# Loads of B from SyncE four steps ahead, loads of C from ScalarE two steps ahead, parts of q and k written and read two steps apart

## The chip, the cores and the metric

The kernel runs on one core of one Trainium2 chip. The metric is the device time of one execution in microseconds (us), lower is better. The engines are TensorE (PE), VectorE (DVE), ScalarE (ACT), GpSimd (POOL) and SyncE (SP), which computes nothing and here issues most transfers. Each works its own list of instructions in order and waits on semaphores; 16 DMA engines carry out the transfers.

## What is computed

One decoder layer over 4 sequences of 512 tokens and 512 channels: attention with 16 heads, a state-space mixer as second branch, and a mixture of 8 experts.

```python
x = x + attn(layernorm(x), w_q, w_k, w_v, w_o)      # 8-bit activations, ternary weights, causal, 16 heads of 32
x = x + ssm(ctx_1024, z=layernorm(x), ...)          # u, delta, B, C come from ctx_1024
x = x + ffn(layernorm(x), ...)                      # top 2 of 8 experts

def step(state, xs):                                # inside ssm, over 512 tokens; state: 512 channels x 16
    d_t, B_t, C_t, u_t = xs
    dA = jnp.exp(d_t[..., None] * A)
    state = state * dA + (d_t * u_t)[..., None] * B_t[:, None, :]
    y_t = jnp.einsum('ben,bn->be', state, C_t)
```

## The kernel before

The kernel has a front (layer norm, quantising, convolution, projections), a main loop, and behind it the output projection, gating, routing and the experts. The change lies in the main loop, with a few lines ahead of it.

**The loop.** It has 16 turns: 4 sequences times 4 groups of 128 channels, which are also 4 heads. A turn has 16 steps (`NST`), one for each state number n. The state-space part of step n: ACT computes dA = exp(delta * A_n) into PSUM (L748), two steps ahead; dBu(n) = du * B_n is computed by DVE for odd n (L1348) and by POOL for even n (L554); DVE scans over the 512 tokens, h(n) (L1365); POOL multiplies, hC(n) = h(n) * C_n (L561); PE adds hC into y three steps later (L999, `accumulate`). h, hC and dBu have four buffers each, and so have B and C.

B_n and C_n are one row of 512 numbers each, needed on all 128 partitions. They lie in DRAM (`bc_rows`) and are loaded by a transfer that repeats the row 128 times, 256 KiB each; `load_B` and `load_C` (L396, L399). SP issues both in `load_turn`, three steps ahead (`AHEAD`): at step n it waits for dBu(n-1), loads B(n+3), waits for hC(n-1), loads C(n+3).

**The attention in the same steps.** Steps 0 to 6: PE computes scores (L1017, L1019, 16 pieces by the table `MAX_STEP`), DVE takes their row maxima (L1384) and splits them in two parts (mhl, L1388, L1389). Step 7: PE transposes mhl (L1085), ACT copies it (mT, L776). Steps 8 to 15 (`AT_STEP`, two pieces a step): PE computes the transposed scores less the maximum (L1031 to L1034), ACT takes the exponential pT (L790), PE multiplies with v (L1044, `values`), and DVE divides by the sum (L1354, L1355).

**q and k of the next turn** are projected by PE at `Q_STEP` 2 and `K_STEP` 5 (`project_qk`, L978), both into one PSUM bank. DVE scales the result (L1371, L1377), ACT makes the f16 high part (L768, L773) and DVE the low part (L1374, L1380), one step later. The two parts share one buffer (`parts`) for q and k. SP writes it to DRAM (L416, `parts_out`) at step `Q_STEP + 1` and `K_STEP + 1`, waits one step later until the write has landed, and reads it back in four transfers that lay the parts out by head (L421, `stack`).

Each engine's order is the order of the code; no scheduler moves anything.

## Time and profile before

| | us |
|---|---|
| median of 3 runs | 1606.54 |
| lowest and highest | 1605.64 and 1610.56 |
| profiled execution | 1596.38 |
| span of its trace | 1594.5 |
| busy PE, POOL, DVE, ACT | 1101.0, 682.0, 929.6, 641.0 |

The span runs from the first to the last instruction of the trace. Busy times are sums over instructions; a matmul whose weights are loaded shows as PE, the load as PEld. The granted clock of PE is given as a share of full speed. A queue (SPq, ACTq) shows issues of DMA, which don't count as busy. An instruction can wait for several things; the profile names what ended its wait. The loop lies between 123.6 and 1102 us.

### The profile page before, as it was taken

What the parts mean: (1) busy time and instruction counts of PE and PEld (TensorE: products, weight loads), DVE (VectorE), ACT (ScalarE), POOL (GpSimd) and SP (SyncE); (2) the same over time, 40 slices, a digit from 0 to 9 for tenths busy, and PEclk for the clock granted to TensorE, in tenths of its full rate; (3) what the DMA queues carried; (4) which work ended last, traced back from release to release, by engine and by line L of the source; (5) the groups of instructions that cost most, each with busy time, mean ns of one, the idle gap of its engine ahead of it and who ended that gap; (6) DMA issues with size and microseconds to landing.
All of it is one profiled execution on the core that took longest, in us unless ns stands there. A gap on an engine that the chain in (4) does not pass through costs nothing.

```text
span 1594.5 us, 25887 instructions
## 1 busy us (share of the span) xinstructions
PE 1101.0 (69%) x6256; PEld 788.3 (49%) x6257; DVE 929.6 (58%) x1589; ACT 641.0 (40%) x1131; POOL 682.0 (43%) x561
## 2 busy tenths in 40 slices
PE   3674967767867868768768767766654029999990
PEld 1232745646645746546646645645434016666650
DVE  5986465475566465564665566575775743433435
ACT  4564444335444334444444444433434642222210
POOL 0006565665666554664664665662000641111110
PEclk8677577667667576677667678667666559999995
DMA  9807977777999966899888889876434232222228
GB/s 348 254 3 147 164 165 146 171 163 158 177 177 160 172 152 143 173 174 152 175 179 155 173 175 160 177 135 191 153 117 135 112 133 79 79 85 86 79 66 322
DMA packets 139781, 245.79 MB, mean 154 GB/s; under 512 B 15552, under 2 KB 40640, under 8 KB 139760
## 3 DMA queue, kind: packets, MB, share of 16 engines
q1 hardware_dynamic: 131776, 222.72, 63.1%
q0 software_dynamic: 5680, 18.65, 3.2%
q10 hardware_dynamic: 2304, 4.20, 0.7%
q8 instruction: 7, 0.11, 0.0%
q14 instruction: 14, 0.11, 0.0%
HBM read 203.49 MB, written 42.02 MB: 154 GB/s over the span
## 4 chain that ended last, share of the span: by engine, by line
PE 33%; issue 21%; DVE 16%; DMA 10%; POOL 10%; ACT 5%; SPq 2%; DVEq 1%; ACTq 1%; POOLq 0%
DMA Bs<-bc_rows 7%; POOL hC L561 6%; PE bank L1044 5%; DVE h L1365 5%; PE bank L1207 5%; PE bank L1189 4%; PE bank L1190 4%; PE bank L999 3%; PE bank L978 2%; DMA k_parts<-parts 1%; DVE mx L1384 1%; DMA o_r<-pair_y 1%; PE bank L1177 1%; ACT vf L758 1%; PE bank L934 1%
## 5 line engine op out<-in xcount | busy, mean ns | idle before, releaser
L561 POOL TENSOR_TENSOR hC<-h,Cs 128x512 f32<-128x512 f32 x256 | 326.6, 1285 | 152.4 <-DVE h L1365 140.6
L748 ACT ACTIVATE bank<-delta,negA 128x512 f32 x256 | 176.8, 691 | 343.2 <-DVE h L1365 343.0
L1365 DVE TENSOR_TENSOR_SCAN h<-bank,dBu 128x512 f32<-128x512 f32 x256 | 306.2, 1211 | 0.0
L1044 PEld LDWEIGHTS bank<-vf,pT 128*128 128x128 f32 x1280 | 245.0, 269 | 67.0 <-ACT pT L790 31.9
L1044 PE MATMUL bank<-vf,pT 128*128 128x33 f32 x1280 | 246.2, 335 | 39.6 <-ACT pT L790 38.8
L554 POOL TENSOR_TENSOR dBu<-du,Bs 128x512 f32<-128x512 f32 x128 | 162.4, 1269 | 232.4 <-DMA Bs<-bc_rows 226.0
L999 PE MATMUL bank<-identF,hC 128*128 128x128 f32 x1024 | 213.3, 349 | 0.9 <-POOL hC L561 0.9
L1348 DVE TENSOR_TENSOR dBu<-bank,Bs 128x512 f32<-128x512 f32 x128 | 88.0, 687 | 196.5 <-DMA Bs<-bc_rows 188.4
L790 ACT ACTIVATE pT<-bank,cqk 128x512 f32<-128x512 f32 (+3 forms) x256 | 130.4, 523 | 163.3 <-PE bank L1034 124.4
L999 PEld LDWEIGHTS bank<-identF,hC 128*128 128x128 f32 x1024 | 166.4, 199 | 11.2 <-issue 7.5
L1017 PE MATMUL bank<-k_st,q_st 128*128 x256 | 84.2, 361 | 87.0 <-DVE mx L1384 45.1
L1384 DVE TENSOR_REDUCE mx<-bank 128x1 f32<-128x128 f32 (+3 forms) x256 | 112.7, 483 | 50.8 <-PE bank L1019 50.8
L1189 PE MATMUL bank<-wg,e_xT 128*128 x468 | 140.8, 314 | 0.0
L1190 PE MATMUL bank<-wu,e_xT 128*128 x468 | 140.8, 314 | 0.0
L614 POOL DMA_INDIRECT pair_y<-e_y,ids x39 | 37.2, 955 | 222.0 <-DVE e_y L1588 222.0
L1031 PE MATMUL bank<-q_st,k_st 128*128 x256 | 104.9, 410 | 17.8 <-ACT mT L776 17.8
L1034 PE MATMUL bank<-mT,shift 128*128 128x512 bf16 (+3 forms) x256 | 105.4, 412 | 0.0
L1017 PEld LDWEIGHTS bank<-k_st,q_st 128*128 x256 | 29.0, 113 | 127.6 <-issue 120.2
L1207 PE MATMUL bank<-wd,e_aT 128*128 (+1 forms) x351 | 82.2, 379 | 1.3 <-DVE e_aT L1582 1.3
L978 PE MATMUL bank<-xqT,wT 128*128 (+1 forms) x136 | 48.5, 496 | 45.8 <-ACT sp_ab L706 45.8
L1577 DVE SCALAR_TENSOR_TENSOR e_a<-bank,e_s 128x352 f32<-128x352 f32 x39 | 20.5, 525 | 99.2 <-ACT e_s L895 99.2
L1354 DVE RECIPROCAL rden<-bank 128x4 f32<-128x4 f32 x64 | 11.1, 174 | 107.4 <-PE bank L1044 107.4
(226 smaller groups left out, 1819.4 us busy)
## 6 DMA issues: line engine op xcount, KB each, us to landing
Bs<-bc_rows SPq DMA_DIRECT2D x256, 256.0 KB, 6.8
Cs<-bc_rows SPq DMA_DIRECT2D x256, 256.0 KB, 6.1
slots_x<-zeros SPq DMA_DIRECT2D x1, 10023.0 KB, 38.0
e_x<-slots_x SPq DMA_DIRECT2D x39, 257.0 KB, 3.2
q_st<-q_parts SPq DMA_DIRECT2D x64, 128.0 KB, 4.4
k_st<-k_parts SPq DMA_DIRECT2D x64, 128.0 KB, 2.9
o_r<-pair_y SPq DMA_DIRECT2D x16, 512.0 KB, 10.2
wg<-in_wg_t SPq DMA_DIRECT2D x8, 704.0 KB, 9.4
```

Source lines behind the costliest of these rows:

```text
L554: nc.gpsimd.tensor_tensor(dBu[:, n % NDB], du[:, c], Bs[n % NBB][:], ALU.mult).then_inc(dBu_pool, 1)
L561: nc.gpsimd.tensor_tensor(hC[:, n % NHC], h[:, n % NH], Cs[n % NCC][:], ALU.mult).then_inc(hC_done, 1)
L748: nc.scalar.activation(ps_dA[(n + 2) % NDA][:], delta[:, nx % 2], ACT.Exp, scale=negA[:, nx % NG, (n + 2) % NST:(n + 2) % NST + 1]).then_i ...
L790: nc.scalar.activation(pT[:, i % NPT, 0:w], ps_sc[i % 2][:, 0:w], ACT.Exp, scale=cqk[:, 0:1]).then_inc(exp_done, 1)
L999: last = mm(ps_y[:, t * P:(t + 1) * P], hC[:, n % NHC, t * P:(t + 1) * P], identF[:], start=n == 0 and t == 0, stop=n == NST - 1, is_trans ...
L1017: mm(ps_max[m % 3][:, 0:w], q_st[:, it % 2, hh, qt * P:(qt + 1) * P], k_st[:, it % 2, hh, 0:w], start=True, stop=False, skip_group_check=True)
L1044: last = mm(ps_o[hh % 2][:, qt * (HD + 1):(qt + 1) * (HD + 1)], pT[:, i % NPT, (qt - kt) * P:(qt - kt + 1) * P], vf[:, kt, hh], start=kt = ...
L1189: mm(bank[1 + c][:, 0:FI], xs, wg16[:, e, part, k], start=first, stop=final)
L1190: last = mm(bank[3 + c][:, 0:FI], xs, wu16[:, e, part, k], start=first, stop=final)
L1207: last = mm(bank[6 + c][:], a, wd16[0:w, e, part, f], start=f == 0 and n_term == 0, stop=f == FK - 1 and n_term == 2)
L1365: v.tensor_tensor_scan(h[:, n % NH], ps_dA[n % NDA][:], dBu[:, n % NDB], 0.0, ALU.mult, ALU.add).then_inc(scan_done, 1)
L1384: v.tensor_reduce(mx[:, qt, hh:hh + 1], ps_max[m % 3][:, 0:(qt + 1) * P], AX, ALU.max).then_inc(max_done, 1)
```

## The change

B and C are taken apart. SP loads B alone, four steps ahead: at step n it waits for dBu(n) and loads B(n+4) into the same buffer. ACT loads C, two steps ahead (`C_AHEAD`): at step n, ahead of its exponential, it waits for hC(n-2) and issues C(n+2) through its own queue. `K_STEP` becomes 6; SP writes q's parts at step 5 and reads them at 7, writes k's at 9 and reads them at 11 (`PARTS_OUT`, `PARTS_IN`). PE does the scores of a step ahead of the projection of q or k in it.

```diff
--- before.py
+++ after.py
@@ -61,7 +61,9 @@
 
 MAX_STEP = [[0, 1], [2, 3, 4], [5, 6], [7, 8], [9, 10], [11, 12], [13, 14, 15]] + [[]] * 9
 AT_STEP = [[i for i in range(16) if 8 + i // 2 == n] for n in range(NST)]
-DT_STEP, Q_STEP, K_STEP = 0, 2, 5
+DT_STEP, Q_STEP, K_STEP = 0, 2, 6
+PARTS_OUT = {5: 0, 9: 1}
+PARTS_IN = {7: 0, 11: 1}
 HEAD_STEP = [11, 13, 14, NST]
 
 DVE_DBU = [1, 3, 5, 7, 9, 11, 13, 15]
@@ -73,7 +75,7 @@
 
 NDA, NDB, NBB, NCC, NH, NHC, NPT = 2, 4, 4, 4, 4, 4, 3
 Q_PARTS, K_PARTS = (0, 0, 1, 1), (0, 1, 0, 1)
-AHEAD = 3
+AHEAD, C_AHEAD = 3, 2
 
 
 class Chain:
@@ -405,6 +407,7 @@
                     sp.wait_ge(d_rows[0], 16)
                     for n in range(AHEAD):
                         load_B(n, 0)
+                    for n in range(C_AHEAD):
                         load_C(n, 0)
             sp.wait_ge(d_rows[1], 16 * (NB - 1))
 
@@ -429,36 +432,37 @@
             stack(q_st[:, 0], Q_PARTS, q_parts, d_q)
             stack(k_st[:, 0], K_PARTS, k_parts, d_k)
 
-            def load_turn(it, steps):
-                for n in steps:
-                    k = n + AHEAD
-                    b = (it + k // NST) // NG
-                    wait_dBu(sp, it, k - NBB)
-                    load_B(k % NST, b)
-                    sp.wait_ge(hC_done, it * NST + k + 1)
-                    load_C(k % NST, b)
-                    if n == Q_STEP + 1:
+            load_B(AHEAD, 0)
+
+            def load_turn(it, last):
+                for n in range(NST):
+                    if not (last and n + NBB >= NST):
+                        wait_dBu(sp, it, n)
+                        load_B((n + NBB) % NST, (it + (n + NBB) // NST) // NG)
+                    if PARTS_OUT.get(n) == 0:
                         sp.wait_ge(q_lo, it + 2)
                         sp.wait_ge(d_q, it * 64 + 64)
                         parts_out(q_parts, parts)
-                    if len(steps) < NST:
+                    if last:
                         continue
-                    if n == Q_STEP + 2:
+                    if PARTS_IN.get(n) == 0:
                         sp.wait_ge(d_parts, it * 32 + 48)
                         apart(sp, sp_steps)
                         stack(q_st[:, (it + 1) % 2], Q_PARTS, q_parts, d_q)
-                    if n == K_STEP + 1:
+                    if PARTS_OUT.get(n) == 1:
                         sp.wait_ge(k_lo, it + 2)
                         sp.wait_ge(d_k, it * 64 + 64)
                         parts_out(k_parts, parts)
-                    if n == K_STEP + 2:
+                    if PARTS_IN.get(n) == 1:
                         sp.wait_ge(d_parts, it * 32 + 64)
                         apart(sp, sp_steps)
                         stack(k_st[:, (it + 1) % 2], K_PARTS, k_parts, d_k)
 
             with sp.Fori(0, TURNS - 1) as it:
-                load_turn(it, range(NST))
-            load_turn(TURNS - 1, range(NST - AHEAD))
+                load_turn(it, False)
+            load_turn(TURNS - 1, True)
+            for k in range(C_AHEAD):
+                sp.wait_ge(d_C[k], (TURNS * (NST // NCC) + 1) * 16)
             sp.wait_ge(d_parts, TURNS * 32 + 16)
 
             sp.wait_ge(main_done, 4)
@@ -722,6 +726,8 @@
             for part in range(4):
                 softplus_mid(0, 1, 0, part)
             take_xd(NB - 1)
+            act.wait_ge(d_rows[0], 16)
+            act.wait_ge(d_rows[1], 16 * (NB - 1))
             act.wait_ge(d_zero, 16)
             act.wait_ge(vf_ones, 1)
             act.wait_ge(q_ev, 1)
@@ -742,6 +748,13 @@
                     if n == NST - 2:
 
                         act.wait_ge(dt_done, it + 2)
+                    k = n + C_AHEAD
+                    act.wait_ge(hC_done, it * NST + k + 1)
+                    if k == NCC - 1:
+                        act.wait_ge(d_parts, it * 32 + 32)
+                    apart(act, act_steps)
+                    act.dma_start(Cs[k % NCC][:], bc_rows[NST + k % NST:NST + k % NST + 1, bass.ds((it + k // NST) % TURNS // NG * S, S)]
+                                  .broadcast_to([P, S])).then_inc(d_C[k % NCC], 16)
                     act.wait_ge(scan_done, it * NST + n + 2 - NDA + 1 + NDB)
                     nx = it if n < NST - 2 else it + 1
                     apart(act, act_steps)
@@ -1069,6 +1082,8 @@
                         pe.wait_ge(dtw_ev, it + 1)
                         mm(ps_misc[:], dt_wc[:], xd[:, bass.ds((it + 1) % TURNS // NG * S, S)],
                            start=True, stop=True).then_inc(dt_ps, 1)
+                    for m in MAX_STEP[n]:
+                        scores(m)
                     if n == Q_STEP:
                         pe.wait_ge(dt_abs, it + 2)
                         pe.wait_ge(dt_relu, it + 2)
@@ -1076,8 +1091,6 @@
                     if n == K_STEP:
                         pe.wait_ge(q_ev, it + 2)
                         project_qk(1, ps_misc[:], (it + 1) % TURNS, k_ps)
-                    for m in MAX_STEP[n]:
-                        scores(m)
                     if n == MT_STEP:
                         pe.wait_ge(mhl_done, it + 1)
                         pe.wait_ge(k_ev, it + 2)
```

SP before, from the load of C(9) over k's parts to the first transfer of k's stack (Bs0 to Bs3 are the buffers):

```order
L399 ISA [waits hC_done]
L399 DMA Cs1_99<-bc_rows 128x512
L416 DMA k_parts<-parts_80 128x1024 [waits d_k,k_lo]
L352 REGISTER_ALU
L396 ISA [waits dBu_pool]
L396 DMA Bs2_104<-bc_rows 128x512
L438 REGISTER_ALU
L399 ISA [waits hC_done]
L399 DMA Cs2_100<-bc_rows 128x512
L455 REGISTER_ALU
L421 REGISTER_ALU [waits d_parts]
L421 DMA k_st_77<-k_parts 32x4x512
```

SP after, from the load of B(12) over k's parts to the first transfer of the stack:

```order
L398 DMA Bs0_102<-bc_rows 128x512
L398 ISA [waits dBu_dve]
L398 DMA Bs1_103<-bc_rows 128x512
L419 DMA k_parts<-parts_80 128x1024 [waits d_k,k_lo]
L354 REGISTER_ALU
L398 ISA [waits dBu_pool]
L398 DMA Bs2_104<-bc_rows 128x512
L398 ISA [waits dBu_dve]
L398 DMA Bs3_52<-bc_rows 128x512
L457 REGISTER_ALU
L424 REGISTER_ALU [waits d_parts]
L424 DMA k_st_77<-k_parts 32x4x512
```

No load of C and no wait for hC_done is left; between the write (L416, now L419) and the wait for d_parts stand two loads of B, where one of B and one of C stood.

ACT before, step 1, from its exponential (bank7) to the start of step 2:

```order
L748 ISA [waits scan_done]
L748 ACTIVATE bank7<-delta_49,negA_107 128x512
L704 REGISTER_ALU
L705 ISA [waits dt_ps]
L705 ISA
L705 ACTIVATE du_50<-bank0,par_106 128x512
L706 ACTIVATE sp_ab_58<-bank0,par_106 128x512
L745 REGISTER_ALU
L748 ISA [waits scan_done]
L748 ACTIVATE bank6<-delta_49,negA_107 128x512
```

ACT after, the same step:

```order
L754 ISA [waits hC_done]
L756 ISA [waits d_parts]
L756 DMA Cs3_101<-bc_rows 128x512
L758 REGISTER_ALU
L761 ISA [waits scan_done]
L761 ACTIVATE bank7<-delta_49,negA_107 128x512
L708 REGISTER_ALU
L709 ISA [waits dt_ps]
L709 ISA
L709 ACTIVATE du_50<-bank0,par_106 128x512
L710 ACTIVATE sp_ab_58<-bank0,par_106 128x512
L756 ISA [waits hC_done]
```

Ahead of the exponential (L748, now L761) stand the wait for hC_done and the load of C(3); the wait for d_parts is there once a turn, since Cs3 lies over the buffer of k's first parts.

PE before, step 5, with k's projection (xqT, wT) after the add of hC(2) and ahead of the scores:

```order
L999 MATMUL bank4<-identF_91,hC_53 128x128 [waits hC_done]
L999 MATMUL bank4<-identF_91,hC_53 128x128 x3
L978 ISA [waits q_ev]
L978 MATMUL bank0<-xqT_64,wT_85 128x512
L978 ISA
L978 MATMUL bank0<-xqT_64,wT_85 128x512
L978 ISA
L978 MATMUL bank0<-xqT_64,wT_85 128x512
L978 ISA
L978 MATMUL bank0<-xqT_64,wT_85 128x512
L1015 REGISTER_ALU
L1017 ISA [waits max_done]
```

PE after, from the last score of step 6 on:

```order
L1028 REGISTER_ALU
L1030 ISA [waits max_done]
L1030 MATMUL bank1<-k_st_77,q_st_55 128x512
L1032 MATMUL bank1<-maskQ_93,identB_92 128x128
L991 ISA [waits q_ev]
L991 MATMUL bank0<-xqT_64,wT_85 128x512
L991 ISA
L991 MATMUL bank0<-xqT_64,wT_85 128x512
L991 ISA
L991 MATMUL bank0<-xqT_64,wT_85 128x512
L991 ISA
L991 MATMUL bank0<-xqT_64,wT_85 128x512
```

k's projection now follows scores 13 to 15, one step later, and stands just ahead of the add of hC(4).

## Rows read from the trace of the kernel before

**Rows 1.** Windows, fifteen turns: busy us (count) by engine, granted clock, DMA share, GB/s.

```profile
195.70:1102.00 906.30, 659.32 (x3880) 508.97 (x3877) 540.81 (x821) 393.33 (x722) 542.16 (x434) 0.70 0.83 163
```

**Rows 2.** Page, the chain that ended last, by line.

```profile
DMA Bs<-bc_rows 7%; POOL hC L561 6%; PE bank L1044 5%; DVE h L1365 5%; PE bank L1207 5%; PE bank L1189 4%; PE bank L1190 4%; PE bank L999 3%; PE bank L978 2%; DMA k_parts<-parts 1%; DVE mx L1384 1%; DMA o_r<-pair_y 1%; PE bank L1177 1%; ACT vf L758 1%; PE bank L934 1%
```

**Rows 3.** Waits: who waited for whom, us in total, times, longest.

```profile
ACT bank L748 <- DVE h L1365: 343.0, 192, 5.7
...
DVE dBu L1348 <- DMA Bs<-bc_rows: 188.4, 57, 7.1
...
PE bank L1085 <- DVE mhl L1389: 72.3, 16, 7.2
...
PE bank L1044 <- ACT pT L790: 38.8, 35, 2.8
```

**Rows 4.** Windows of one first half and two second halves of turns.

```profile
622.70:650.60 27.90, 16.08 (x92) 10.15 (x90) 21.17 (x35) 12.32 (x22) 16.89 (x14) 0.72 0.66 140
712.20:743.90 31.70, 28.02 (x169) 23.49 (x169) 11.79 (x20) 13.98 (x27) 17.66 (x15) 0.71 0.92 156
832.10:860.10 28.00, 27.23 (x168) 23.52 (x169) 11.67 (x18) 14.07 (x26) 16.16 (x14) 0.68 0.90 167
```

**Rows 5.** Timeline of DVE in one turn: start, us, instruction, [idle before, releaser].

```profile
643.67 0.69 DVE L1348 TENSOR_TENSOR dBu<-bank,Bs 128x512 f32<-128x512 f32 x1
...
647.83 1.22 DVE L1365 TENSOR_TENSOR_SCAN h<-bank,dBu 128x512 f32<-128x512 f32 x1
651.71 0.69 DVE L1348 TENSOR_TENSOR dBu<-bank,Bs 128x512 f32<-128x512 f32 x1 [2.66 <-DMA Bs<-bc_rows]
...
661.12 0.69 DVE L1348 TENSOR_TENSOR dBu<-bank,Bs 128x512 f32<-128x512 f32 x1 [6.47 <-DMA Bs<-bc_rows]
```

**Rows 6.** Timeline of PE in the same turn.

```profile
632.61 1.89 PE L978 MATMUL bank<-xqT,wT 128*128 x4 [2.70 <-ACT sp_ab L706]
...
655.08 1.92 PE L1044 MATMUL bank<-vf,pT 128*128 128x33 f32 x8 [2.50 <-ACT pT L790]
...
664.49 1.92 PE L1044 MATMUL bank<-vf,pT 128*128 128x33 f32 x8 [0.93 <-ACT pT L790]
...
672.81 1.07 PE L1044 MATMUL bank<-vf,pT 128*128 128x33 f32 x8
...
677.63 1.07 PE L1044 MATMUL bank<-vf,pT 128*128 128x33 f32 x8 [0.33 <-ACT pT L790]
```

**Rows 7.** Timeline of ACT in the same turn.

```profile
653.74 0.69 ACT L748 ACTIVATE bank<-delta,negA 128x512 f32 x1 [3.28 <-DVE h L1365]
654.36 1.14 ACT L790 ACTIVATE pT<-bank,cqk 128x512 f32<-128x512 f32 x2
```

**Rows 8.** Windows of two stretches of PE work: clock and DMA behind the engines.

```profile
655.10:664.50 9.40, 8.47 (x41) 7.26 (x41) 3.01 (x4) 3.18 (x7) 3.72 (x3) 0.50 0.92 180
...
672.80:677.60 4.80, 4.50 (x41) 3.98 (x40) 2.40 (x6) 3.48 (x7) 2.23 (x3) 1.00 0.85 175
```

**Rows 9.** Timeline of SP's queue in the same turn.

```profile
646.10 0.33 SPq L416 DMA_DIRECT2D k_parts<-parts  x1
...
654.61 1.77 SPq L421 DMA_DIRECT2D k_st<-k_parts  x4
656.57 0.37 SPq L396 DMA_DIRECT2D Bs<-bc_rows  x1
```

**Rows 10.** DMA issues: kind, queue, count, KB each, median us to landing.

```profile
Bs<-bc_rows SPq DMA_DIRECT2D x256, 256.0 KB, 6.8
...
k_parts<-parts SPq DMA_DIRECT2D x16, 256.0 KB, 6.6
```

**Rows 11.** Tile out: durations in ns, min/median/max, first and last start.

```profile
L915 ACTq DMA_DIRECT2D out<-o_o x16: 337/338/383, 1567.5 to 1592.0; - x16
```

**Rows 12.** Timeline of POOL in the same turn.

```profile
649.21 1.26 POOL L561 TENSOR_TENSOR hC<-h,Cs 128x512 f32<-128x512 f32 x1
```

**Rows 13.** Windows of a stretch ahead of the loop.

```profile
67.00:70.00 3.00, 1.82 (x12) 1.03 (x12) 2.86 (x8) 1.20 (x2) 0.00 (x0) 0.50 1.01 180
```

## The prediction

> **What bounds the kernel now.** I read the page's chain first, then the waits of each engine, and then one turn of the main loop (622.7 to 682.3 us) on the timelines of the engines. Fifteen of the sixteen turns take 906.3 us, 60.4 us each, and no engine is busy throughout: PE 659.3, POOL 542.2, DVE 540.8, ACT 393.3 us [rows 1]. In the chain the tile Bs has 7% [rows 2], which is 0.07 x 1594.5 = 112 us, and the list of waits says that DVE stood 188.4 us waiting for B in 57 places [rows 3]. A reader is tempted to take one of these as the prize. The next rows say why not.
>
> A turn has two halves. In the first (steps 0 to 7) DVE scans, takes the row maxima and converts q and k; in the example it is busy 21.17 of 27.90 us. In the second (steps 8 to 15) PE does the transposed scores and the products with v: one second half of 31.70 us has PE busy 28.02 and DVE 11.79 us [rows 4]. DVE's waits for B lie almost all in the second half: 2.66 us before 651.71, 6.47 us before 661.12 [rows 5]. During the longer one (654.7 to 661.1) PE had work: it idled 2.50 us before 655.08 and 0.93 us before 664.49, and its rows between these two carry no idle time [rows 6]. So the scan is late, but PE, which decides when the turn ends, mostly has work queued. What a late B costs PE is the time for which PE waits for the exponentials pT: over the whole trace 38.8 us in 35 places [rows 3]. The link is ACT's order: the exponential for the next scan (L748) stands ahead of those for PE (L790), and it waits for the scan that waits for B. It ran at 653.74, after the dBu of 651.71 and scan 8, and two pT followed at 654.36 [rows 5, 7].
>
> A second half of 28.00 us has PE busy 27.23 us, against 28.02 of 31.70 us [rows 4]: equal work, and the difference is gaps. The clock matters as much as any wait. The products of four scores and their neighbours took from 655.08 to 664.49, 9.41 us, at a granted clock of 0.50, and from 672.81 to 677.63, 4.82 us, at 1.00 (1.2 and 2.4 GHz) [rows 6, 8].
>
> Why is B late? SP issues B and C in turn, and each C waits for a product of POOL. And k's stack stood behind the write of k's parts: the write was issued at 646.10, the stack at 654.61, and B(11) only at 656.57 [rows 9]. Loads of B take 6.8 us to land at the median, the write of k's parts 6.6 [rows 10].
>
> **The change part by part.** *B without C before it.* B(n+4) now waits only for dBu(n), which frees its buffer. B(11) could be issued after dBu(7), at 643.67 + 0.69 = 644.4 [rows 5], 12 us sooner than now, and 12 us is more than the 6.8 us that it needs. The waits for B in the second half go, and with them most gaps of PE. What is late next is scan 8: scan 7 started at 647.83 [rows 5]; 1.2 us later comes k's low part (0.6 us), then dBu (0.6) and scan 8 (1.2), so that the exponential starts at about 651.5 and pT at 652.2 instead of 654.36. That leaves 0.4 us of the 2.50 us gap; over all turns I keep 0.5 us each. Gain: 38.8 - 16 x 0.5 = 31 us. Bounds: nothing (the B's are late again) and 38.8, or more if the loads' rate is the only limit (below).
>
> *Parts two steps apart.* SP no longer stands between a write and the read behind it. Here that stand was 8.5 us, 646.10 to 654.61 [rows 9]; it is the cause of the same gaps and counted with them.
>
> *C issued by ACT.* ACT gets 256 issues of DMA. Its queue shows that instruction only at the end of the kernel, at 338 ns [rows 11]: 256 x 0.34 = 87 us. Most of it lies beside a wait: ACT stood idle for the scan before 192 of the 256 L748, for 343 us [rows 3], and the new issue stands just ahead of that wait. The other 64 cost 64 x 0.34 = 22 us of ACT, in second halves, where ACT is busy 13.98 of 31.70 us [rows 4]. I take 3 us, between 0 and 22. The new wait, for hC(n-2), stands ahead of everything that ACT does in a step, the pT that PE waits for among it. hC(6) was done at 649.21 + 1.26 = 650.5, and the exponential of step 8 ran at 653.74 [rows 7, 12]; at its new time, 651.5, 1 us is to spare. Since scan n+2 has that same product as its own condition (four buffers of h), the wait costs little as long as C is on time. C(n+2) is issued ahead of scan n's exponential and needed behind scan n+2, two to three steps; at 27.90 / 8 = 3.5 us a step that is 7 to 10 us against the 6.8 us that a load of the same size needs [rows 4, 10]. This is the thinnest margin.
>
> *k at step 6, scores before the projections.* For q, PE fills a wait with two scores that DVE doesn't miss: nothing. The k projection now stands behind scores 13 to 15, and DVE needs it right after scan 6. Score 15 waits for the maximum of score 12; from there DVE has one dBu and one scan, 1.8 us, while PE does a score and four matmuls, of which q's took 1.89 us at 632.61 at the half clock [rows 6] and would take half of that at the full one. DVE waits 0 to 0.7 us: 0.3 x 16 = 5 us lost. Against it k's low part (0.6 us of DVE) moves behind mhl, for which PE waits 72.3 us in all, 4.5 us a turn [rows 3]; but the pT behind it still waits for scan 8, which comes no sooner. I count 4 us gained, between 0 and 0.6 x 16 = 10.
>
> Sum: 31 - 3 - 5 + 4 = 27 us. The profiled execution took 1596.4 us (span 1594.5 and 1.9 around it), so 1569 us for it. The median of the runs, 1606.5, lies 10.1 us above it; the forecast is 1606.5 - 27 = 1579.
>
> *A floor from the DMA engines.* From 67.0 to 70.0, with only loads of B and C in SP's queue, the DMA engines were busy 1.01 and moved 180 GB/s [rows 13]. A turn moves 32 x 256 KiB and 1.5 MiB of parts, 9.96 MB; at 180 GB/s it can't be shorter than 55.3 us. From 60.4 us that leaves 5.1 us a turn, 82 us in all, whatever the order of the issues. My 27 us bring a turn to 58.7 us, 94% of that rate.
>
> The Trainium skill (DMA: Bandwidth & Descriptors, section "Issuing engines are not separate DMA queues") says that transfers issued from several engines run on the same 16 DMA engines, and only the time of issuing is saved. By it C's own queue adds no rate and the sum above stays; if it did add rate, the floor would fall. No trace here shows both queues loaded at once.
>
> **The rivals.** *The floor is reached (A).* With B four ahead the loop runs as fast as the transfers come, and a PE without gaps has the full clock for a larger share of the turn. For: the DMA engines are busy 0.83 over the loop and no engine over 73% [rows 1]. Against: in a second half without gaps PE still has 27.23 us of work, at a mean clock of 0.68 [rows 4]. The floor itself gives 1606.5 - 82 = 1525; between it and the forecast, at 57 us a turn, the gain is 3.5 x 16 = 56 us: 1550, the number I give A.
>
> *Nothing changes (B).* Issued sooner, B's still land late: the stacks of q at step 7 and of k at step 11 (512 KiB each, 2.9 us at 180 GB/s) stand in SP's queue ahead of the next B, and the k projection takes its 5 us. For: the rate is near its cap. Against: the bursts of now come from SP's stop, and a B has 12 us. 1606.
>
> *C on ACT's path (C), slower.* The place is steps 8 to 15. ACT issues C ahead of each step's exponentials, and PE waits for those. If all 8 issues of a second half come out on PE's path, they cost 8 x 0.34 x 16 = 43 us, more than the gaps give: 1606.5 - 31 + 43 + 5 - 4 = 1620. It decides from where a step of PE leaves ACT less than 0.34 us: at the half clock a step takes 4.7 us and ACT needs 0.69 + 1.14 = 1.8 us and a part of its issues, at the full clock 2.4 us [rows 6, 7], which is just enough. Against it: ACT is busy less than half of a second half.
>
> *The change isn't what it says:* B(n+4) could be held by dBu(n) as long as by hC(n-1) now. But DVE's dBu(7), at 643.67, came before scan 7, and hC(6) only after 649.21 [rows 5, 12]. Out.
>
> **How the numbers follow.** Forecast 0.55, A 0.20, B 0.10, C 0.15. Runs of this kernel tell a change from none at about 0.3%, 4.8 us. Faster: the forecast and A, 0.75; same: B, 0.10; slower: C, 0.15. The forecast's own range is 1565 (all gaps, mhl's 10 us, no wait for k) to 1598 (ACT's 22 us uncovered). The range over the cases takes in A's 1550 with some of what lies below, and half of C: 1545 to 1612.
>
> **What would show it.** Right: DVE's waits for B fall from 188.4 us to below 50 and PE's for pT to about 10; second halves come to 28 to 29 us with PE busy 27 to 28; DVE waits 5 us in all before k's conversion (L1377 of before), and ACT's waits for the scan shrink by about the 87 us of issue. Wrong: POOL or ACT waiting over 20 us for C or hC (C); waits for B above 100 us (B); turns under 57.5 us with the DMA engines busy 0.9 or more (A). The sum holds the loop's mean granted clock at 0.70 [rows 1]; if that moves by more than 0.03, the terms are right only by accident.

## The result, and the profile after

The changed kernel took 1541.63 us (median of 4 runs, 1536.02 to 1548.12) against 1606.09 (1598.16 to 1610.56) for the kernel before: the ratio is 0.9605, with an interval of 0.9552 to 0.9659. Timed twice more beside other kernels (E8, E15), it gave 0.9735 and 0.9699. The three average 0.968, a gain of 51 us. I forecast 27 us, and the first median lies below my range; the other two (1554.8 and 1553.4) lie inside it, at about twice the gain that I forecast. Medians here are of all runs of a kernel, ratios of its fast runs alone.

The profiled execution took 1548.12 us (span 1546.3), 48.3 us less than that of before. The chain of the work that ended last, page after, by engine and by line:

```profile
PE 41%; DVE 22%; issue 16%; DMA 9%; ACT 5%; POOL 2%; ACTq 1%; DVEq 1%; SPq 1%; POOLq 0%
PE bank L1057 9%; DVE h L1378 6%; DMA Cs<-bc_rows 6%; PE bank L1220 5%; PE bank L1202 5%; PE bank L1203 5%; PE bank L1012 4%; DVE mx L1397 4%; PE bank L991 2%; PE bank L1044 2%; DVE dBu L1361 2%; PE bank L1047 1%; DMA o_r<-pair_y 1%; POOL hC L565 1%; ACT pT L803 1%
```

The 7% of B [rows 2] are gone, and C, which was in no place of that line, has 6%, 93 us. The waits of after (total us, times, longest):

```profile
ACT bank L761 <- DVE h L1378: 272.2, 163, 8.2
POOL hC L565 <- DMA Cs<-bc_rows: 97.4, 46, 3.4
PE bank L1098 <- DVE mhl L1402: 58.8, 16, 4.3
PE bank L1012 <- POOL hC L565: 20.0, 14, 3.3
PE bank L1057 <- ACT pT L803: 13.7, 33, 0.5
```

Against [rows 3]: DVE waits for B no longer at all (188.4), POOL's waits for B fell from 226.0 to 10.1 us, PE's waits for the exponentials fell from 38.8 to 13.7 us, those for mhl from 72.3 to 58.8, and ACT's for the scan by 71 us. New are POOL's 97.4 us for C, and behind them PE's 20.0 us for hC.

Where the time went is best read by halves of turns. I cut 14 turns (the second to the fifteenth) where the projection of v begins and where the first transposed score begins. Windows of the first halves, before and then after: the first row gives the stretch, its length, busy us (count) of PE, PEld, DVE, ACT and POOL, the granted clock, the DMA share and GB/s; the last row sums all 14.

```profile
195.70:226.20 30.50, 14.80 (x93) 9.08 (x91) 25.39 (x38) 12.32 (x22) 19.19 (x17) 0.77 0.76 158
...
sum 408.00, PE 220.80 PEld 136.64 DVE 328.16 ACT 172.43 POOL 259.38; mean PE 15.77 PEld 9.76 DVE 23.44 ACT 12.32 POOL 18.53
```

```profile
191.50:219.70 28.20, 18.06 (x91) 10.49 (x90) 23.21 (x36) 12.37 (x22) 19.15 (x16) 0.75 0.81 166
...
sum 398.30, PE 239.86 PEld 140.50 DVE 319.27 ACT 172.09 POOL 261.62; mean PE 17.13 PEld 10.04 DVE 22.80 ACT 12.29 POOL 18.69
```

The second halves of before, and then of after:

```profile
286.70:319.50 32.80, 27.76 (x169) 23.94 (x170) 12.23 (x19) 13.55 (x26) 17.93 (x15) 0.71 0.71 160
...
524.00:560.30 36.30, 35.02 (x168) 30.41 (x169) 12.71 (x20) 13.87 (x26) 19.53 (x16) 0.50 0.91 168
...
949.40:977.10 27.70, 23.61 (x168) 20.21 (x169) 11.31 (x18) 13.74 (x26) 16.07 (x13) 0.82 0.95 174
...
sum 437.40, PE 398.17 PEld 341.62 DVE 170.56 ACT 193.68 POOL 248.81; mean PE 28.44 PEld 24.40 DVE 12.18 ACT 13.83 POOL 17.77
```

```profile
336.00:364.60 28.60, 27.19 (x164) 23.58 (x167) 12.15 (x17) 14.26 (x27) 17.79 (x15) 0.66 0.73 196
...
504.70:534.50 29.80, 24.17 (x165) 20.73 (x168) 14.20 (x21) 14.11 (x27) 18.55 (x16) 0.79 0.86 190
...
795.30:820.20 24.90, 23.12 (x164) 20.05 (x167) 12.14 (x17) 14.05 (x27) 17.71 (x15) 0.78 0.85 217
...
sum 399.60, PE 357.20 PEld 308.11 DVE 181.72 ACT 198.15 POOL 248.31; mean PE 25.51 PEld 22.01 DVE 12.98 ACT 14.15 POOL 17.74
```

First halves went from 29.1 to 28.5 us and second halves from 31.2 to 28.5: 9.7 + 37.8 = 47.5 us over 14 turns, all of the difference.

The averages mislead, though. PE is idle as long as before in a second half (31.2 - 28.4 = 2.8 us, and 28.5 - 25.5 = 3.0), as if no gap had gone. The halves fall into three classes by mean granted clock. Number of halves, mean length and mean idle time of PE in each:

| second halves | 0.62 or less | 0.64 to 0.75 | 0.76 or more |
|---|---|---|---|
| before | 3: 34.7, idle 2.0 | 10: 30.6, idle 2.9 | 1: 27.7, idle 4.1 |
| after | 1: 31.9, idle 1.3 | 5: 28.7, idle 1.5 | 8: 28.0, idle 4.2 |
| E1, loads alone | 2: 31.6, idle 0.8 | 8: 28.6, idle 1.5 | 4: 27.6, idle 3.5 |
| E2, parts alone | 5: 33.0, idle 2.2 | 9: 31.2, idle 4.0 | 0 |
| E10, C three ahead | 0 | 14: 28.8, idle 1.4 | 0 |
| E12, quarter loads | 1: 31.9, idle 0.8 | 4: 28.4, idle 1.0 | 9: 24.9, idle 1.4 |

In the middle class the half lost 1.8 us (30.56 to 28.74), 1.4 of it idle time of PE. Eight halves of after then ran at a higher clock, with PE busy 3.4 us less, and won only 0.7 us more: there PE idles 4.2 us. The one half of before at the high clock, 27.7 us, was no longer than these. What PE waits for is in the chain of one of them (changed kernel, 504 to 534 us, shares by line):

```profile
by line: DMA Cs<-bc_rows 39.6%; PE bank L1057 20.1%; PE bank L1012 9.2%; issue 6.6%; POOL hC L565 4.2%; ACT pT L803 4.2%; PE bank L1044 4.1%; DVE h L1378 3.8%; PE bank L1047 2.7%; DVE parts L1393 2.1%; DVE dBu L1361 2.0%; PE bank L1046 1.8%
```

The 39.6% are a single load of C, 11.9 us from 520.6 on. In the chain of 337 to 364 us, a half at 0.66, C doesn't appear, and PE's lines have it. The other halves agree: on PE's timeline 18.9 us of its waits for hC lie in the eight halves at the high clock and 0.4 us in the six others. So a late C counts where PE has the high clock.

### The profile page after: what moved, and what is told of

Read it like the earlier page. It is cut to its first block, busy times and chain, and to the rows that moved or that the text cites. A ratio compares the mean times of both kernels' runs of the same rounds, so it can differ in the third digit from the quotient of the medians.

```text
span 1546.3 us, 25873 instructions
## 1 busy us (share of the span) xinstructions
PE 1077.1 (70%) x6203; PEld 758.4 (49%) x6257; DVE 927.6 (60%) x1589; ACT 645.9 (42%) x1131; POOL 683.9 (44%) x561
## 4 chain that ended last, share of the span: by engine, by line
PE 41%; DVE 22%; issue 16%; DMA 9%; ACT 5%; POOL 2%; ACTq 1%; DVEq 1%; SPq 1%; POOLq 0%
PE bank L1057 9%; DVE h L1378 6%; DMA Cs<-bc_rows 6%; PE bank L1220 5%; PE bank L1202 5%; PE bank L1203 5%; PE bank L1012 4%; DVE mx L1397 4%; PE bank L991 2%; PE bank L1044 2%; DVE dBu L1361 2%; PE bank L1047 1%; DMA o_r<-pair_y 1%; POOL hC L565 1%; ACT pT L803 1%
## 5 line engine op out<-in xcount | busy, mean ns | idle before, releaser
L565 POOL TENSOR_TENSOR hC<-h,Cs 128x512 f32<-128x512 f32 x256 | 330.6, 1295 | 319.5 <-DVE h L1378 180.7
L761 ACT ACTIVATE bank<-delta,negA 128x512 f32 x256 | 177.1, 692 | 306.3 <-DVE h L1378 272.2
L1057 PEld LDWEIGHTS bank<-vf,pT 128*128 128x128 f32 x1280 | 224.6, 249 | 42.2 <-ACT pT L803 18.1
L1057 PE MATMUL bank<-vf,pT 128*128 128x33 f32 x1280 | 227.9, 318 | 21.2 <-ACT pT L803 13.7
L1012 PE MATMUL bank<-identF,hC 128*128 128x128 f32 x1024 | 202.1, 334 | 20.0 <-POOL hC L565 20.0
L1012 PEld LDWEIGHTS bank<-identF,hC 128*128 128x128 f32 x1024 | 157.0, 187 | 37.3 <-POOL hC L565 22.5
L558 POOL TENSOR_TENSOR dBu<-du,Bs 128x512 f32<-128x512 f32 x128 | 162.4, 1269 | 14.7 <-DMA Bs<-bc_rows 10.1
L1030 PE MATMUL bank<-k_st,q_st 128*128 x256 | 89.4, 375 | 105.1 <-DVE mx L1397 74.4
L1044 PE MATMUL bank<-q_st,k_st 128*128 x256 | 100.1, 391 | 18.1 <-ACT mT L789 18.1
L1030 PEld LDWEIGHTS bank<-k_st,q_st 128*128 x256 | 28.5, 111 | 153.7 <-issue 150.9
L1047 PE MATMUL bank<-mT,shift 128*128 128x384 bf16 (+3 forms) x224 | 84.3, 376 | 0.0
L1190 PE MATMUL bank<-identF,e_x 128*128 128x128 f32 x156 | 24.4, 280 | 67.5 <-issue 66.0
```

The lines of the kernel that those rows point to most:

```text
L558: nc.gpsimd.tensor_tensor(dBu[:, n % NDB], du[:, c], Bs[n % NBB][:], ALU.mult).then_inc(dBu_pool, 1)
L565: nc.gpsimd.tensor_tensor(hC[:, n % NHC], h[:, n % NH], Cs[n % NCC][:], ALU.mult).then_inc(hC_done, 1)
L761: nc.scalar.activation(ps_dA[(n + 2) % NDA][:], delta[:, nx % 2], ACT.Exp, scale=negA[:, nx % NG, (n + 2) % NST:(n + 2) % NST + 1]).then_i ...
L1012: last = mm(ps_y[:, t * P:(t + 1) * P], hC[:, n % NHC, t * P:(t + 1) * P], identF[:], start=n == 0 and t == 0, stop=n == NST - 1, is_trans ...
L1044: mm(ps_sc[i % 2][:, 0:w], k_st[:, it % 2, hh, kt * P:(kt + 1) * P], q_st[:, it % 2, hh, kt * P:S], start=True, stop=False, skip_group_che ...
L1057: last = mm(ps_o[hh % 2][:, qt * (HD + 1):(qt + 1) * (HD + 1)], pT[:, i % NPT, (qt - kt) * P:(qt - kt + 1) * P], vf[:, kt, hh], start=kt = ...
```

## The experiments

**Which part of the change does it?** E1 keeps the new loads and takes the rest back; E2 has the parts, k at step 6 and the scores ahead, with before's loads.

```diff
 E1, against the changed kernel
-DT_STEP, Q_STEP, K_STEP = 0, 2, 6
-PARTS_OUT = {5: 0, 9: 1}
-PARTS_IN = {7: 0, 11: 1}
+DT_STEP, Q_STEP, K_STEP = 0, 2, 5
+PARTS_OUT = {3: 0, 6: 1}
+PARTS_IN = {4: 0, 7: 1}
 ... (scores behind the projections)
```

> Only the loads are changed: B four steps ahead by SP, C two steps ahead by ACT. k's projection stays at step 5 ahead of its scores, parts are written and read one step apart as before. Theory L (the loads carry the gain, by ending PE's waits behind a late B): ratio to before 0.965 to 0.975, second halves with a granted clock of about 0.72. Theory K (k's projection at step 6 shortens PE's idle stretch ahead of the second half, and that brings the clock back sooner): ratio 0.98 to 0.99, second halves at about 0.67 as before and about 29 us long.

> Only the parts are changed: k's projection at step 6, scores ahead of projections, parts written and read two steps apart. B and C are loaded by SP three ahead as before. Theory L: ratio 0.99 to 1.00, waits for B stay above 120 us. Theory K: ratio 0.97 to 0.98 and second halves with a clock of 0.72 or more although B is still late.

E1: 1570.85 us, ratio 0.9791 [0.9722, 0.986]. E2: 1602.77, ratio 0.9987 [0.9932, 1.0042], nothing that can be told. The product of the two is 0.978; the whole change has 0.968. So about 16 us seem to come only when both are made, but the two intervals alone are 11 and 9 us wide to each side. The profiled halves say it better. Over the 14 turns the first halves changed by +11.4 us in E1, -4.1 in E2 and -9.7 in the whole change: 17.0 us come only with both. The second halves changed by -35.5, +8.5 and -37.8 us: 10.8 more, and there the clock differs too.

By halves, E1 gains in the second (28.7 us a turn, 28.6 at the middle clock, as the whole change has) and loses in the first (30.0 against 29.1). E2 leaves B late (waits of E2):

```profile
POOL dBu L556 <- DMA Bs<-bc_rows: 183.6, 59, 7.1
DVE dBu L1350 <- DMA Bs<-bc_rows: 141.9, 47, 5.8
```

What E1 loses in the first half stands in DVE's groups of 195 to 1020 us (count, busy us, mean ns of one, idle before); before, then E1, then the whole change:

```profile
L1380 DVE TENSOR_TENSOR parts<-pT,parts 128x512 f16<-128x512 f32 x14 | 17.2, 1226 | 0.0
L1389 DVE TENSOR_TENSOR mhl<-mx,mhl 128x16 bf16<-128x16 f32 x14 | 10.4, 742 | 0.5
L1388 DVE CAST mhl<-mx 128x16 bf16<-128x16 f32 x14 | 4.6, 329 | 0.5
```

```profile
L1393 DVE TENSOR_TENSOR parts<-pT,parts 128x512 f16<-128x512 f32 x14 | 17.8, 1274 | 0.0
L1402 DVE TENSOR_TENSOR mhl<-mx,mhl 128x16 bf16<-128x16 f32 x14 | 16.6, 1185 | 0.5
L1401 DVE CAST mhl<-mx 128x16 bf16<-128x16 f32 x14 | 14.7, 1050 | 0.5
```

```profile
L1402 DVE TENSOR_TENSOR mhl<-mx,mhl 128x16 bf16<-128x16 f32 x15 | 17.4, 1162 | 0.5
L1401 DVE CAST mhl<-mx 128x16 bf16<-128x16 f32 x15 | 11.6, 771 | 0.5
L1390 DVE TENSOR_TENSOR pT<-bank,scale_row 128x512 f32<-128x512 f32 x15 | 10.1, 671 | 4.1 <-PE bank L991 4.1
L1393 DVE TENSOR_TENSOR parts<-pT,parts 128x512 f16<-128x512 f32 x15 | 10.2, 683 | 0.0
```

Ahead of mhl stood k's low part, the cast and the subtraction: 1.23 + 0.33 + 0.74 = 2.30 us before. With B on time they are 1.27 + 1.05 + 1.19 = 3.51 us. With k at step 6 the low part is behind mhl, and 0.77 + 1.16 = 1.93 us are left. In E2 the cast and the subtraction have 0.64 + 1.16 = 1.80 us. So moving k is worth 0.5 us a turn where B is late and 1.6 where it is on time (by the lengths of the first halves 0.3 and 1.5); the difference, 1.1 x 14 = 15 us, is most of the 17.0 us.

**Is it POOL that holds DVE?** The slow casts of 16 columns ran while POOL worked. DVE and then POOL in the same turn of the changed kernel (start, us, instruction, idle before):

```profile
445.57 1.22 DVE L1401 CAST mhl<-mx 128x16 bf16<-128x16 f32 x1
446.82 1.19 DVE L1402 TENSOR_TENSOR mhl<-mx,mhl 128x16 bf16<-128x16 f32 x1
```

```profile
445.49 1.26 POOL L558 TENSOR_TENSOR dBu<-du,Bs 128x512 f32<-128x512 f32 x1 [0.22 <-POOL sp_ab L541]
446.71 1.26 POOL L565 TENSOR_TENSOR hC<-h,Cs 128x512 f32<-128x512 f32 x1
```

Each ends with the POOL instruction beside it. E5 moves the five products by which POOL prepares the next turn's delta to steps at which DVE has no mhl to make; E6 does the same to E1.

```diff
 E5, against the changed kernel
-DELTA_STEP = [4, 5, 6, 7, 8]
+DELTA_STEP = [8, 9, 10, 11, 12]
```

> The changed kernel with POOL's five products of the next turn's delta moved from steps 4 to 8 to steps 8 to 12 (DELTA_STEP). Theory P (DVE's operations with two inputs in SBUF, and its cast, stand until POOL's current operation ends; POOL is busy when DVE splits the maxima at step 6, which costs cast and subtraction 0.77 and 1.16 us instead of 0.18 each): both fall towards 0.18 us, first halves are 0.8 to 1.5 us a turn shorter, 13 to 24 us in all, ratio to before 0.945 to 0.953. Rival (the two are slow for a reason of their own, or POOL's other products take the place): no change, 0.960, or slower if POOL is now late in the second half.

> The kernel with the loads alone (e1) and the same move of POOL's five products. Theory P says that e1 missed part of the gain since POOL, no longer held by a late B, was busy at DVE's conversions: k's low part 1.27, cast 1.05, subtraction 1.19 us a turn. With POOL free they come near 0.67, 0.18 and 0.18: up to 2.5 us a turn, ratio to before 0.955 to 0.965 instead of 0.979. Rival (the parts' two steps carry the interaction, by SP's stops): stays at 0.975 to 0.98.

> The changed kernel again, unchanged, on the same chip as e5, for a comparison of the two. Every theory expects the ratio 0.960.

E5: 1539.91 us, 0.9653 [0.9611, 0.9695]; on the same chip the changed kernel again (E8) 1554.8, 0.9735 [0.9687, 0.9783]. E6: 1566.88, 0.9832 [0.9761, 0.9903]. The durations of the two instructions in E5 (minimum, median, maximum in ns):

```profile
L1401 DVE CAST mhl<-mx x16: 174/175/1193, 160.5 to 1001.6; 128x16 bf16<-128x16 f32 x16
L1402 DVE TENSOR_TENSOR mhl<-mx,mhl x16: 174/175/176, 160.7 to 1001.9; 128x16 bf16<-128x16 f32 x16
```

175 ns instead of 874 and 1184 at the median: the stand was POOL's doing. PE's wait for mhl, 58.8 us in the changed kernel, fell by 22.7 us, 1.4 a turn:

```profile
PE bank L1098 <- DVE mhl L1402: 36.1, 16, 3.3
```

First halves came to 27.0 us (28.5): the collision cost them 1.5 us a turn, 24 us in all. Second halves came to 29.0 (28.5); POOL's five products are there now, though that these are the reason was not shown. Every run of E5 is faster than every run of E8, and by the two ratios 13 us are won.

E6 missed what I expected of it, 0.955 to 0.965. The cast and the subtraction fell to 175 ns there too and first halves from 30.0 to 27.8 us, but second halves rose from E1's 28.7 to 30.6 us, with DVE waiting 82.4 us for B again. Why B is late there stays open; moving the five products is no gain in every version.

The Trainium skill (SBUF — State Buffer, section "Who interferes with whom") says that a DVE instruction with two inputs in SBUF contends with a GpSimd instruction that reads SBUF, that a cast can, where it runs in a mode that uses both ports, and that one with at most a single input there, outside those modes, doesn't. The trace agrees: the subtraction took from 0.18 to 1.19 us, the cast from 0.17 to 1.24, and DVE's dBu, with one input in PSUM, took 0.66 to 0.69 us in all its 128 places.

**Do two queues matter?** E3 has C issued by SP behind each B, with the same distance of two steps, and nothing on ACT.

```diff
 E3, against the changed kernel (and ACT's issue taken out)
+                    k = n + C_AHEAD
+                    if not (last and k >= NST):
+                        sp.wait_ge(hC_done, it * NST + k + 1)
+                        load_C(k % NST, (it + k // NST) // NG)
```

> The changed kernel, but C(n+2) is issued by SP, behind its wait for hC(n-2), instead of by ACT. If the queue of ACT matters (two rings share the DMA engines, and ACT issues without SP's stops): 1% to 3% slower than the changed kernel, ratio to before 0.97 to 0.99. If only the distance matters: the ratio of the changed kernel, 0.96, or a little better since ACT is freed of 87 us of issue.

1541.4 us, 0.9623 [0.9555, 0.9691]: no different from the change (0.9605 to 0.9735), within some 11 us either way. So neither the cost of ACT's 256 issues nor a gain from its own queue can be told from the times. The trace does show a difference: with SP issuing C, POOL stands 36.9 us for it, where it stood 97.4 us in the changed kernel (and 41.5 us for B, where it stood 10.1). The ten second halves at the high clock have 26.9 us, where the changed kernel's eight have 28.0.

What counts is the order: B no longer waits behind a C that isn't due. SP's stand for hC, before and then in E3, with POOL's for C in E3 last:

```profile
SPq L399 <- POOL hC L561: 447.6, 145, 8.5
SPq L401 <- POOL hC L567: 65.3, 85, 1.6
POOL hC L567 <- DMA Cs<-bc_rows: 36.9, 24, 3.3
```

**Do k's step and the gap of the parts act apart?** E13 keeps k at step 6 and sets the read one step behind the write; E14 sets k to step 5, behind which the scores follow as in E1, with the read two steps behind the write.

```diff
 E13, against the changed kernel
-PARTS_OUT = {5: 0, 9: 1}
-PARTS_IN = {7: 0, 11: 1}
+PARTS_OUT = {3: 0, 7: 1}
+PARTS_IN = {4: 0, 8: 1}
 E14, against E1
-PARTS_OUT = {3: 0, 6: 1}
-PARTS_IN = {4: 0, 7: 1}
+PARTS_OUT = {3: 0, 7: 1}
+PARTS_IN = {5: 0, 9: 1}
```

> The changed kernel with the parts written and read one step apart as before (q written at step 3 and read at 4, k at 7 and 8); k's projection stays at step 6 and the scores ahead of it. Theory P (the parts half of the change earns its gain because k's low part leaves the stretch ahead of mhl, where POOL blocks DVE): first halves as the changed kernel's, 28.5 us; the wait of SP costs little since B is four ahead: ratio to before 0.96 to 0.972. Rival (SP's stop between write and read is what the parts half cures): first halves 28.5 but second halves above 29.5, waits for B back above 60 us, ratio 0.975 or more.

> The loads alone (e1, k's projection at step 5 ahead of its scores) with the parts written and read two steps apart (q at 3 and 5, k at 7 and 9). Theory P: first halves stay at 29.9 us as in e1, ratio 0.972 to 0.98. Rival: first or second halves as in the changed kernel, ratio 0.96 to 0.967.

> The changed kernel, unchanged, beside e16 and the two others. Ratio to before 0.96 to 0.975. First halves 28.5 us as in both its profiles so far; whether the second halves are 28.5 or 29.9 us goes with their granted clock, and work over clock plus idle time gives their length.

E13: 1587.97 us, 0.9908 [0.9863, 0.9954]; E14: 1564.04, 0.976 [0.9682, 0.9838]; beside them the changed kernel (E15) 1553.39, 0.9699 [0.9634, 0.9763]. First halves: E13 28.8 us, E14 29.9, the changed kernel 28.5; so k's step, with the scores ahead of it, gives the first half. Second halves: E13 30.9, E14 28.3. In E13 B is late again (waits of E13, SP's queue last):

```profile
POOL dBu L558 <- DMA Bs<-bc_rows: 91.5, 30, 5.6
DVE dBu L1361 <- DMA Bs<-bc_rows: 49.9, 26, 4.0
SPq L110 <- DMA k_parts<-parts: 85.5, 15, 7.2
SPq L419 <- DVE parts L1393: 71.9, 15, 5.6
```

SP stands 71.9 us for k's low part and 85.5 us for its write to land (q's: 78.3 and 45.2), and each B behind it is issued later. In the changed kernel the only such wait above 2 us is that for k's write, 47.0 us. Which of the stands makes B late was not taken apart: E1 has 92.9 us for k's write and 77.9 for q's low part, and its second halves have 28.7 us. With k at step 5 the wider gap is worth little (E14 against E1: 0.976 and 0.979).

**Is the rest a limit of the transfers?** E7 (loads of before) and E12 (loads of the change) load a quarter of each B and C in the loop; the rest of each buffer keeps old values, so y isn't the reference's. The engines' instructions in the loop stay; two or three full loads ahead of the loop fill the buffers first.

```diff
 E12; E7 likewise
-            def load_B(n, b):
-                sp.dma_start(Bs[n % NBB][:], bc_rows[n:n + 1, bass.ds(b * S, S)].broadcast_to([P, S])).then_inc(d_B[n % NBB], 16)
+            def load_B(n, b, w=P):
+                sp.dma_start(Bs[n % NBB][:, 0:w], bc_rows[n:n + 1, bass.ds(b * S, w)].broadcast_to([P, w])).then_inc(d_B[n % NBB], 16)
 ... (C likewise, and the loads ahead of the loop)
```

> The kernel before, with every load of B and C inside the loop cut to 128 of 512 columns (the rest of the buffers keeps old values, so y is not the reference's); all orders and waits stay. If a late B is what the loads change cures: the loads land in 3 to 4 us, DVE's waits for B fall from 188 to below 40 us, ratio 0.965 to 0.98 like the loads alone. If the distance or SP's order is the thing: waits for B stay above 100 us and the ratio above 0.985.

> The changed kernel with every load of B and C in the loop cut to 128 of 512 columns (the rest of the buffers keeps old values, so y is not the reference's). If loads still cost time after the change: the second halves fall from 28.5 to below 27 us, ratio 0.93 to 0.95. If the change has hidden them: 0.96 as the changed kernel.

E7: 1544.7 us, 0.9667 [0.9604, 0.973]. E12: 1529.33, 0.958 [0.9512, 0.9648]. Before, smaller loads win 3.3%; after the change about 1% is left (0.958 against a mean of 0.968), which is no more than the spread of the change's own three values.

E7 is also the kernel before with B on time, and it has the collision on DVE in the same way:

```profile
L1391 DVE CAST mhl<-mx x16: 937/941/1203, 158.8 to 1008.9; 128x16 bf16<-128x16 f32 x16
L1392 DVE TENSOR_TENSOR mhl<-mx,mhl x16: 1184/1186/1189, 160.0 to 1009.8; 128x16 bf16<-128x16 f32 x16
```

Its first halves are longer than before's, 30.4 against 29.1 us, as E1's are (30.0). Second halves of E12:

```profile
948.30:973.30 25.00, 23.59 (x167) 20.24 (x168) 12.21 (x18) 14.01 (x26) 17.65 (x15) 0.78 0.28 73
sum 369.60, PE 352.16 PEld 302.10 DVE 169.93 ACT 197.18 POOL 252.94; mean PE 25.15 PEld 21.58 DVE 12.14 ACT 14.08 POOL 18.07
```

At the high clock PE now idles 1.4 us instead of 4.2, and the halves have 24.9 us instead of 28.0. Part is lost again in the first halves (29.2 against 28.5).

**Would an earlier C do it, then?** E10 loads C three steps ahead (`C_AHEAD` 3), E11 is E5 with the same.

> The changed kernel with C loaded three steps ahead instead of two (C_AHEAD 3, ACT waits for hC(n-1)). Theory: POOL's 97 us of waiting for C, and PE's 20 us for hC behind it, are what is late next; both fall below half, ratio to before 0.950 to 0.957. Rival: ACT now waits for a product of POOL one step younger, in its own path to the exponentials: no gain or 0.96 to 0.98.

> The changed kernel with both: POOL's products of delta at steps 8 to 12 and C three ahead. If the two effects add: first halves 27.0 us, second halves 28.0 us, ratio to before 0.94 to 0.955, the fastest of all. If POOL is the bound of the second half then: second halves at 29 us or more and a ratio of 0.96.

E10: 1568.7 us, 0.9832 [0.9757, 0.9906]; E11: 1564.58, 0.9798 [0.9745, 0.985]. Both are slower than the changed kernel (0.9605 to 0.9735), each compared through before, and the two gains that I hoped for don't add (E11's first halves 27.6 us, second 30.4). The waits of E10:

```profile
POOL hC L565 <- PE bank L1012: 97.9, 49, 2.5
ACT bank L761 <- POOL hC L565: 84.8, 67, 2.7
```

ACT now stands for hC, since it issues C(n+3) only behind hC(n-1), and its exponentials stand behind the issue: 84.8 us, where the two-step version has 13.6. All 14 second halves are alike:

```profile
226.90:255.70 28.80, 27.72 (x166) 23.80 (x167) 12.26 (x18) 14.20 (x26) 17.70 (x15) 0.65 0.87 193
...
981.60:1010.20 28.60, 27.52 (x166) 23.61 (x167) 12.22 (x18) 14.20 (x26) 17.75 (x15) 0.66 0.97 189
sum 403.50, PE 383.55 PEld 328.39 DVE 168.38 ACT 199.14 POOL 252.21; mean PE 27.40 PEld 23.46 DVE 12.03 ACT 14.22 POOL 18.02
```

PE has the smallest idle time of any version with full loads (1.4 us) and never the high clock. First halves have 29.2 us (28.5); that ACT's wait is what lengthens them is likely and was not shown.

**Can idle matmuls win the clock?** An idle matmul is one whose result nothing reads. E4 puts 16 of them into the changed kernel at step 7, where PE waits for mhl; E9 puts 8 into before at step 8, where PE waits for the first pT.

```diff
 E4, against the changed kernel; E9 puts range(8) into before, ahead of values(0)
+                        pe.wait_ge(k_ev, it + 2)
+                        for _ in range(16):
+                            mm(ps_misc[:, 256:512], identB[:], wT_f[:, 0:256], start=True, stop=True,
+                               skip_group_check=True)
                         pe.wait_ge(mhl_done, it + 1)
-                        pe.wait_ge(k_ev, it + 2)
```

> The changed kernel with 16 extra matmuls of 256 columns a turn, whose result nobody reads, at step 7 while PE waits for mhl: 1.7 us at the full clock, 3.4 at the half, in a wait of some 4 us. If the idle stretch of PE ahead of the second half sets when the clock returns: second halves get a higher granted clock than 0.72 and the kernel is 0.5% to 3% faster than the changed one, ratio to before 0.93 to 0.955. If the clock follows something else: 0.96 unchanged or slightly slower.

> The kernel before with 8 extra matmuls of 256 columns a turn, whose result nobody reads, at step 8 between the second transposed score and the first product with v, where PE stands 1 to 2.5 us for the first pT; 0.9 us at the full clock, 1.7 at the half. B stays late. Theory G (PE idle at the start of the second half keeps the clock low for longer, and the loads gained by ending that idle time): second halves get a granted clock above the 0.66 of before, towards 0.70, and the kernel is 0.5% to 2% faster though it does more work. Rival (the clock follows the load of the whole turn, or chance): clock 0.66 and a ratio of 1.00 to 1.01.

E4: 1550.39 us, 0.970 [0.9617, 0.9784]; E9: 1603.58, 1.0027 [0.9983, 1.007]. The mean granted clock rose, in E4's first halves from 0.76 to 0.83, in E9's second from 0.66 to 0.70, and no time was won. Second halves of E4 have 28.2 us (28.5 in the change), those of E9 31.5 (31.2 before), where the idle matmuls are among PE's work.

**The best version.** E5 was run again as E16, beside E15:

> The changed kernel with POOL's products of delta at steps 8 to 12 (e5 again), for the comparison with the changed kernel on one chip. First halves 27.0 us; total 0.5% to 1% below the changed kernel if the second halves don't give it back, equal if they do (PE idles 0.5 us more a turn there).

1537.75 us, 0.9618 [0.956, 0.9676]. Against the changed kernel of the same chip it is 0.992 both times (0.9653 to 0.9735, 0.9618 to 0.9699). The intervals against before overlap, but in both pairs every run of it is faster than every run of the changed kernel. It has the change's loads and parts, and POOL's delta at steps 8 to 12.

## Why the prediction missed

The sum was 31 - 3 - 5 + 4 = 27 us for 16 turns, 24 us for the 14 turns cut above. These gained 47.5 us, and the whole profiled execution 48.3. Point by point, over the 14 turns:

- *B without C before it, 31 us (27 for 14 turns): the mechanism is right, its size can't be told apart from the clock's.* Waits of DVE for B went, and PE's for pT fell by 25 us (31 expected). With after's lengths by class and before's counts, a second half would have (3 x 31.9 + 10 x 28.74 + 28.0) / 14 = 29.4 us, down from 31.2: 26 us. With before's lengths and after's counts it would have (34.7 + 5 x 30.56 + 8 x 27.7) / 14 = 29.2 us, so that 28 us go to the clock and 10 to B. E10 speaks for the first: its second halves have the mean clock of before's, 0.66, and are 2.4 us shorter, 34 us. I took SP's stand between write and read, 8.5 us, as a cause of the late B. In it SP issued a B and a C, and in all it stood 33.8 us for the write of k's parts to land and 447.6 us for hC; E2, with the wider gap alone, left B late.
- *ACT's issues, 3 us: nothing that E3 can tell.* The cover was what I named: ACT's waits for the scan shrank by 71 us (87 expected).
- *C on time: put at nothing, and missed.* The thinnest margin didn't hold: POOL waited 97.4 us for C, above my sign of 20 us for rival C, and PE 20.0 us for hC behind it. This went against the gain and can't explain why it was larger.
- *The wait for k, 5 us: it is there.* DVE waits 4.1 us for the projection (the row of L1390 above).
- *The first halves: k's low part, 4 us, was mis-sized, and this is the first failed step.* I priced it at 0.6 us on DVE. In the turn that I read it took 0.67 us at 645.40, and the cast behind it 0.18; over all turns of before it is another matter (minimum, median, maximum in ns):

```profile
L1380 DVE TENSOR_TENSOR parts<-pT,parts x16: 667/1591/1755, 154.9 to 1063.3; 128x512 f16<-128x512 f32 x16
```

  The mean is 1.23 us, because POOL worked beside it (in E6, with POOL's products moved, it took 0.66 to 0.67 us in all 16 turns), and with B on time POOL works there more often, on the cast and the subtraction too. I never asked what a POOL without waits would collide with. The loads alone made first halves 0.8 us a turn longer (E1), which I had put at nothing, and k's step with them made the same halves 1.5 us shorter. Net, first halves gained 9.7 us, where my two terms gave 4 - 5 = -1: 11 us missing. Of the 9.7 us, the three instructions ahead of mhl are 0.37 x 14 = 5 us and DVE's waits for B in first halves, which I had left out, another 4.9; k's wait takes 4 away, and some 4 us stay without a name.
- *The clock held at 0.70: the second failed step.* I had said that the terms hold only if the loop's mean clock stays within 0.03 of 0.70 [rows 1]. It came to 0.74:

```profile
191.80:1018.90 827.10, 613.71 (x3660) 458.70 (x3704) 524.85 (x792) 382.55 (x694) 528.55 (x422) 0.74 0.82 174
```

  Second halves went from 0.66 to 0.73, and by the two weighings above this is worth 12 to 28 us. Their 28.5 us hit my 28 to 29 by luck: I had PE busy 27 to 28 us in them, and it was busy 25.5 and idle 3.0. In E15, the same kernel again, the clock's part is 3.5 us by the first weighing.

So the second halves gained 38 us, from B on time and the clock, and the first halves 10, together the 47.5 where my terms gave 24. The further distance to the first median is the spread between runs: 0.9605 to 0.9735 for one kernel.

Of the rivals, *the floor* (A, 1550) had the size right and the reason wrong. Turns came to 57.0 us, under its 57.5, but the DMA engines were busy 0.82 of the loop and not 0.9. It took 180 GB/s as a cap [rows 13], and second halves moved up to 217 GB/s; E3, with one queue:

```profile
787.90:812.90 25.00, 23.23 (x165) 20.11 (x168) 12.42 (x18) 13.48 (x26) 17.37 (x15) 0.78 0.95 227
```

*Nothing changes* (B) is what E2 does, and nearly what E13 does; its reason, SP's stand for k, is real in E13. *C on ACT's path* (C), slower, didn't come about at two steps, though its sign did (POOL's waits for C). At three steps, in E10, ACT's path does suffer, from a wait for hC and not from the price of the issue.

What stays open is why the clock is high in one half and not in the next of the same kernel. Fewer gaps don't settle it: E10 has the fewest of all versions with full loads and stays at 0.66, E12 has as few and 9 halves at the high clock, and in E9 a filled gap raised it without a gain. The runs show only that the changed kernel has more such halves. Its mean clock over a whole execution was 0.746 to 0.773 in all 16 runs, and 0.716 to 0.748 in the 58 of before that were timed beside the experiments; but E2 had 0.733 to 0.756 in before's time.

## What to carry to other kernels

An engine that is freed from its waits collides with others: look at what will run beside it then, and measure parts of a change together as well as alone, since one part (k at step 6) was worth 1.6 us a turn once the other was made, and 0.5 without it. Averages over stages at different clocks can hide a gain: sort the stages by granted clock first, then compare gaps within a class. Here it was worth much to take a transfer out of the way of those that wait behind it in a queue, and nothing that could be told to give it a queue of its own.

## What the runs showed of the hardware

- A cast or subtraction of 16 columns on DVE took 0.17 us at the median where POOL's products were moved away (E5) and 1.2 us beside a POOL product (445 to 448 us of the changed kernel); k's low part, 512 columns, took 0.67 to 1.76 us. I had not expected a small instruction to cost as much as a large one.
- Filling gaps with idle matmuls raised the granted clock (0.76 to 0.83 in E4's first halves) and won no time.
- Loads of a quarter of the size landed in 2.9 us (C) instead of 6.4 and won about 1% behind the change, 3.3% in before. The landing times of B and C themselves hardly changed with the order of issue (6.8 and 6.1 us before), while those of the stacks rose, q's from 4.4 to 7.1 us and k's from 2.9 to 6.2 (page after: destination, queue, count, KB, median us to landing), and the change gained all the same:

```profile
Bs<-bc_rows SPq DMA_DIRECT2D x256, 256.0 KB, 6.8
Cs<-bc_rows ACTq DMA_DIRECT2D x256, 256.0 KB, 6.4
```
